# The one-hots of an edge sum, moved from VectorE to GpSimd

## The edit

GpSimd makes the one-hot of a tile just ahead of the gather of this tile, one tile in one instruction, and VectorE makes none. VectorE's instruction made four one-hots at once, 12 to 16 tiles ahead. TensorE now waits for the one-hot of each tile rather than for each fourth. The buffers, the gathers, the products and their order stay.

```diff
             d, b = n // TE, n % RING
             G.wait(s_sm, n - RING + 1)
+            nc.gpsimd.tensor_scalar(oh[b], iota, loc[d][:, n % TE:n % TE + 1], None, ALU.is_equal).then_inc(s_oh, 1)
             e.indirect_dma_start(msg[b][:, 0:C], None, table[d], bass.IndirectOffsetOnAxis(
                 ap=idx[d][:, n % TE:n % TE + 1], axis=0)).then_inc(s_ga[b], 16)
 
-        oh_all = ar(R2 + RING * W, RING * P).rearrange("p (j c) -> p j c", c=P)
-        four = [P, 4, P]
-
-        def onehots(n):
-
-            b, c = n % RING, n % TE
-            vec.tensor_tensor(oh_all[:, b:b + 4, :], iota.unsqueeze(1).broadcast_to(four),
-                              loc[n // TE][:, c:c + 4].unsqueeze(2).broadcast_to(four),
-                              ALU.is_equal).then_inc(s_oh, 1)
-
         def sum_tile(e, n):
 
             b = n % RING
             e.wait_ge(s_ga[b], 16 * (n // RING + 1))
-            if n % 4 == 0:
-                e.wait_ge(s_oh, n // 4 + 1)
+            e.wait_ge(s_oh, n + 1)
...
                 if n % 4 == 1 and n + 3 < 2 * TE:
                     load_columns(n + 3)
-                if n % 4 == 3 and n + RING - 3 < 2 * TE:
-                    onehots(n + RING - 3)
...
                 e.wait_ge(s_pj, SLOTS)
-                for n in range(0, RING, 4):
-                    onehots(n)
```

## The computation

```python
def _typed_pass(feat, W, bias, src_idx, dst_idx, etypes, norm_per_edge, n):
    proj = jnp.einsum('ni,rio->rno', feat, W)
    m = proj[etypes, src_idx] + bias
    m = m * norm_per_edge[:, None]
    return segment_sum(m, dst_idx, num_segments=n)
...
x = x + _L0_gnn_ref(xn, ...) + _L0_mix_ref(xn[None], ...)[0]
```

## Baseline

| what | before |
|---|---|
| median of three runs | 2081.24 us (2080.63 to 2082.88) |
| the profiled execution, and its span | 2076.78 us, 2074.9 us |
| TensorE matmuls, weight loads | 95%, 66% of the span |
| VectorE, ScalarE, GpSimd | 55%, 29%, 50% of the span |
| mean granted TensorE clock | 0.976 of full |

### Its profile

One profiled execution on the slowest core, in us unless ns is written; L12 is line 12 of the kernel. 1 busy time (PEld: TensorE's weight loads), 2 busy tenths in 40 slices (PEclk: granted clock), 3 DMA queues, 4 the chain that ended last, 5 costly groups with the idle time before them and its releaser, 6 DMA issues.

```text
span 2074.9 us, 26429 instructions
## 1 busy us (share of the span) xinstructions
PE 1962.3 (95%) x8235; PEld 1364.0 (66%) x8235; DVE 1138.9 (55%) x2452; ACT 607.1 (29%) x1262; POOL 1032.8 (50%) x1014
## 2 busy tenths in 40 slices
PE   7999999999999999999799799999998399999997
PEld 3446544456666666555465477888887388888896
DVE  4999990056666666444588667555657711111111
ACT  2333333322222222222433322222223722222232
POOL 0000001077777777777677777777774123333332
PEclk9999999999999999999999999999997699999999
DMA  8332236466666666666755554333334754454572
GB/s 292 155 149 96 114 150 246 160 185 197 195 188 199 196 187 190 209 213 203 180 172 180 157 160 120 104 101 104 104 102 114 270 165 112 123 130 108 130 200 62
DMA packets 136486, 333.20 MB, mean 161 GB/s; under 512 B 25344, under 2 KB 65952, under 8 KB 135072
## 3 DMA queue, kind: packets, MB, share of 16 engines
q1 hardware_dynamic: 80064, 199.64, 26.4%
q0 software_dynamic: 52992, 130.09, 25.5%
q10 hardware_dynamic: 3296, 1.80, 0.3%
HBM read 202.71 MB, written 128.71 MB: 160 GB/s over the span
## 4 chain that ended last, share of the span: by engine, by line
PE 83%; DMA 5%; DVE 4%; ACT 3%; POOL 2%; issue 2%; SPq 1%; DVEq 0%; POOLq 0%
PE bank L679 32%; PE bank L748 15%; PE bank L1947 10%; PE bank L1958 9%; PE bank L1876 3%; PE bank L1867 3%; PE bank L586 3%; POOL arena L725 2%; DMA arena<-table_bwd,arena 2%; DVE arena L773 2%; PE bank L1805 1%; PE bank L1844 1%; DMA table_fwd<-arena 1%; PE bank L1916 1%; ACT arena L1674 1%
## 5 line engine op out<-in xcount | busy, mean ns | idle before, releaser
L679 PE MATMUL bank<-arena,work 128*128 128x512 f32 x1600 | 732.8, 594 | 2.2 <-ACT arena L672 1.3
L773 DVE TENSOR_TENSOR arena<-arena,bank 128x257 f32 x880 | 370.5, 421 | 384.7 <-PE bank L748 310.6
L725 POOL DMA_INDIRECT arena<-table_fwd,arena x440 | 437.9, 995 | 142.9 <-issue 97.8
L725 POOL DMA_INDIRECT arena<-table_bwd,arena x440 | 432.9, 984 | 144.4 <-issue 93.5
L748 PE MATMUL bank<-arena 128*128 128x257 f32 x1760 | 478.4, 386 | 21.5 <-DMA arena<-table_bwd,arena 13.9
L679 PEld LDWEIGHTS bank<-arena,work 128*128 128x128 f32 x1600 | 299.2, 190 | 278.2 <-issue 261.4
L672 ACT ACTIVATE arena<-bank 128x512 f32<-128x512 f32 x400 | 239.3, 598 | 704.6 <-PE bank L679 700.0
L748 PEld LDWEIGHTS bank<-arena 128*128 128x128 f32 x1760 | 319.0, 191 | 133.1 <-issue 62.9
L1017 POOL DMA_INDIRECT out<-xn,work x56 | 89.4, 1597 | 251.0 <-DVE xn L192 181.6
L734 DVE TENSOR_TENSOR arena<-cst,arena 128x512 f32<-128x512 f32 x220 | 151.1, 688 | 99.2 <-PE bank L679 99.2
L1691 ACT ACTIVATE arena<-bank,work 128x256 f32<-128x256 f32 (+1 forms) x280 | 120.6, 431 | 285.5 <-PE bank L1947 278.8
(11 more groups left out here) (315 smaller groups left out, 1581.7 us busy)
## 6 DMA issues: line engine op xcount, KB each, us to landing
table_fwd<-arena SPq DMA_DIRECT2D x100, 512.0 KB, 2.6
table_bwd<-arena SPq DMA_DIRECT2D x100, 512.0 KB, 3.2
arena<-in_W SPq DMA_DIRECT2D x35, 1024.0 KB, 5.6
arena<-in_W SPq DMA_DIRECT2D x2, 4096.0 KB, 14.0
arena<-table_fwd,arena POOLq DMA_INDIRECT x440, 3.3
arena<-table_bwd,arena POOLq DMA_INDIRECT x440, 2.8
work<-x_transposed SPq DMA_DIRECT2D x50, 128.0 KB, 3.7
mix_rows<-arena SPq DMA_DIRECT2D x25, 256.0 KB, 2.7
```

Of the source, the lines that this page charges most:

```text
L679: last = pe.matmul(ps[4 + s % 2][:, :], xT[t % 2][:, k * P:(k + 1) * P], ar(W_off[d] + k * 4096 + c * 512, 512), start=(k == 0), stop=(k = ...
L725: e.indirect_dma_start(msg[b][:, 0:C], None, table[d], bass.IndirectOffsetOnAxis(ap=idx[d][:, n % TE:n % TE + 1], axis=0)).then_inc(s_ga[b ...
L773: vec.tensor_tensor(to, to, ps[sum_bank(n)][:, 0:W], ALU.add).then_inc(s_ac, 1)
```

## Forecast, written ahead of the run

The prediction took GpSimd, issuing gathers without a pause, as the bound: 880 x 0.4 = 352 us, less 13 us of waits and some 10 us on gathers, gave +329 us and 2410 us, range 2290 to 2530 us.

## Measured

Change in run time: +25.5%.

The changed kernel takes 2610.77 us (2606.13 to 2614.09, 8 runs) against 2079.93 us (2077.32 to 2082.88, 8 runs) for the kernel before in the same comparison: a ratio of 1.255, 95% interval 1.2536 to 1.2563. It is 531 us slower. The profiled execution has a span of 2606.7 us, before 2074.9 us.

What follows compares the result with a forecast made beforehand.

Steps and rivals of the forecast that it cites:

- GpSimd has no room, and what is added to it goes to the end: Stretch of the gathers, 417.0 to 1569.7 us: a gather costs about 1.25 us whatever the rest does, 1100 of 1154 us.
- The VectorE time that is freed buys nothing directly: Stretch of the gathers: 151.1 us taken from VectorE buys nothing directly, as VectorE waits for TensorE there.
- A compare costs about 0.3 us: GpSimd, 880 compares of 128 columns: 0.22 to 0.4 us each, say 0.3 us, estimated from a fill and a two-input addition.
- the upper end of the estimate, 0.4 us: GpSimd's compare of 128 columns: highest value of the estimated 0.22 to 0.4 us.
- Starting one more instruction costs 0.1 us: GpSimd, each tile: 0.1 us to start one more instruction, an estimate; with the compare a tile costs 0.4 us more.
- 13 us of waits: Gathers' waits on TensorE above the bare gap: 250 x 0.05 = 13 us, subtracted from the added time.
- the way named for the other side: GpSimd's 0.30 us gap: the compare fits in, gathers keep their pace, kernel takes 2070 us; faster by over 0.2%: chance 0.02.
- The gathers gain 10 us by meeting VectorE less: Gathers above the median may meet VectorE less: some 10 us subtracted from the added time.
- the prediction's 43 us before: Gathers of the kernel before: time above the median, 995 against 946 ns, 43 us in all.
- the predicted +329 us: Sum for the stretch of the gathers: 352 us, less 13 us of waits, less some 10 us of gathers.

## Review

### Why the prediction was wrong in its size

The prediction said 2410 us (2290 to 2530) and slower with a chance of 0.96; it was slower, but 2611 us. The main cause of the outcome: on GpSimd each compare takes 629 ns in the median and 676 ns in the mean, 880 of them 595 us, in series with the gathers on the one engine that had hardly any free time. With the same compares one by one on VectorE, the rest of the change kept, the kernel takes 2066.4 us; with half of the columns compared on GpSimd, 2454.2 us.

- *GpSimd has no room, and what is added to it goes to the end.* Right, but for a part of the gap (see the fourth point). The gathers ran at one in 1.311 us before, and 0.946 us of gather and a gap of 0.30 us, 1.25 us together, stood in nearly every tile. The stretch of the gathers grew by 536 us, and the 500 us behind it stayed within 4 us. Halving the columns took 154 us off GpSimd's tiles and 157 us off the kernel.
- *The VectorE time that is freed buys nothing directly.* Right: VectorE fell from 55% to 40% busy, and its additions waited 921 us for products instead of 311 us. With one-hots one by one on VectorE, 117 us more of work there than in the kernel before, the kernel was not slower.
- *A compare costs about 0.3 us.* This is the step that failed. It took the fixed part, some 0.1 us, from a fill and a two-input addition of the trace. The compare of 128 columns took 629 ns and one of 64 columns 468 ns: 2.5 ns a column, and 0.31 us fixed, three times the guess. The 0.3 us left 0.2 us for the columns, which took 0.32 us. So of the 0.33 us that were missing some 0.21 us are the fixed part and 0.12 us the columns, and the upper end of the estimate, 0.4 us, lacked mostly the fixed part. A fill of 128 columns in the same place took 0.22 us, just the lower end of the estimate; an addition in the compare's form took 624 ns, and a compare against a constant 536 ns but at no better pace (1.968 us a tile, with the addition 1.951 us). So a row of one form of instruction was carried to another, whose fixed part is larger. This term was 264 us and measured 595 us, of which 41 us are compares drawn out beyond the median (next point but one).
- *Starting one more instruction costs 0.1 us.* Wrong the other way. The idle time before gathers and compares together fell from 287 to 184 us, as a part of the 0.30 us gap absorbs another instruction: with a fill of 0.22 us on GpSimd ahead of each gather, and the one-hots left on VectorE, a tile grew by 0.095 us only. The term was +88 us less 13 us of waits, and measured -104 us. This is also what was true in the way named for the other side, that the compare fits into the gap. Beside the fill 0.16 us of gap was left, beside the compare 0.17 + 0.04 us, so 0.14 and 0.09 us of the gap could be used, not 0.63 us.
- *The gathers gain 10 us by meeting VectorE less.* Their mean above their median did fall, from 995 and 984 against 946 ns to 1039 against 1030 ns, from 38 us in all to 8 us; the prediction's 43 us before took the first direction's mean for both. But each gather behind a compare is 84 ns longer in the median, and the compares meet VectorE in their turn (mean 676 against 629 ns, 41 us). The gathers cost 44 us more. The 84 ns behind a compare were in no term of the sum.

The three errors are +331, -179 and +54 us, in sum the 206 us between the predicted +329 us and the +535 us of the stretch. A fixed cost for turning between compare and gather was tried as a cause: with four compares in a row ahead of every fourth gather the kernel still took 2568.6 us, and a compare 0.59 us. That the estimate of starting an instruction was too high while the compare's was too low made the miss smaller than the compare's alone: that is luck.

### What to carry to other kernels

Before work is moved to an engine that is "50% busy", look at its pace in the stretch where the work goes: here GpSimd was issued without a pause there, and the kernel paid about 88 us for each 0.1 us that a tile grew (157 us were gained when a tile shrank by 0.18 us). Take the price of an instruction from a row of the same form and size; where there is none, the fixed part is what is most easily missed, and the range has to be wide enough to hold it. Each of 880 small compares on GpSimd paid that part, 0.31 us by the two sizes measured, so a compare that VectorE does in 283 ns was not saved by being put there.

### What was not expected of the hardware

- A one-input GpSimd instruction of this form is far from VectorE's speed: 629 against 283 ns for the same 128x128 compare in float32. The Trainium skill, GPSIMD Engine Reference, section "Engine selection", calls one-input work on GpSimd roughly line-rate. At 2.5 ns a column and 0.31 us fixed the runs here do not agree, and the measurement decides.
- GpSimd's instructions grow when they meet certain work of VectorE. The timeline of the changed kernel, VectorE and GpSimd:

```profile
701.49 0.69 DVE L512 TENSOR_TENSOR work<-arena 128x1024 f16<-128x1024 f16 x1 [0.24 <-issue]
...
701.82 1.17 POOL L725 TENSOR_SCALAR arena<-cst,arena 128x128 f32<-128x128 f32 x1
...
704.22 0.63 POOL L725 TENSOR_SCALAR arena<-cst,arena 128x128 f32<-128x128 f32 x1
```

  The compare that began inside a VectorE instruction with both inputs in SBUF took 1.17 us, and its neighbours 0.63 us. Over the whole trace, 191 of the 880 compares ran beside such an instruction, and 106 of these took over 5% more than the median; of the other 689 one did. These 191 hold 40.7 of the 41 us that the compares took beyond their median. The gathers show it too: in the kernel before, 167 of the 168 gathers that took over 5% more than their median ran beside such an instruction. The Trainium skill, SBUF — State Buffer, section "Who interferes with whom", says that a VectorE instruction with two inputs in SBUF contends with a GpSimd instruction that reads SBUF, over a shared read interface. By that rule the compare's added 0.54 us are a wait for that interface; the trace agrees as to which instructions meet.
- The one-hots made one at a time on VectorE, 283 ns each in the median and 268 us in all, did not lose to four at a time, 151 us in all: 2066.4 us against 2078.9 us, a gain of 0.6%. The gathers took 853 us in place of 871 us in the two traces. The old form reads two inputs from SBUF, the new one reads one and a value for each partition. The gathers that took over 5% more than their median fell from 168 to 93, and of these the ones that ran beside a one-hot from 102 to 43. That points to the form as the reason, but form and size were changed together.
- TensorE was 77% busy in the stretch of the gathers in place of 96%, and the mean clock that it was granted there was 0.95 in place of 0.99, both near the upper of its two levels (2.4 GHz). Its products of tiles took 430 in place of 386 ns in the mean, but 380 ns in the median in both kernels. As it waits for gathers there, this did not set the end.
